# A two-layer decoder on one core: constants loaded inside the first layer's program, and the second layer's rounds reordered

### Which function is being tuned?

```
x = LN(x + linear_attention(x))          # layer 0: 16 heads, squared scores, causal
x = LN(x + cross_attention(x, context))  # 16 heads, RMS-normed q and k
x = LN(x + moe16(x))                     # top 4 of 16 experts in 2 of 4 groups, and 2 shared
x = LN(x + attention(x))                 # layer 1: 16 heads, 4 kv heads, causal softmax
x = LN(x + cross_attention(x, context))  # 32 heads of 8, RMS norm per head
x = LN(x + moe8(x))                      # top 2 of 8 experts
```

### Which lines change?

Four things are done.

- **Constants.** The program that loads them is gone. ACT issues the same 15 transfers at the start of layer0, the head mask `hm16` first and under a semaphore of its own (`fx.head_mask`), then loads its function table. Engines wait for `fx.ready` only where they use constants.
- **Start of layer0.** `load_channels(0)` stands ahead of the 13 other loads. The vectors are turned in `turn_vectors`, called ahead of the variances, and PE and ACT go into the projections at `folded` 2 (weights folded); `folded` 5 is waited for after `inputs(-1, 0)`. POOL sets `V2` to zero after `folded` 2.
- **Rounds of layer1.** `sa_v` stands ahead of the turns of W 2 and 3. `xb_ktr` is copied out by DVE instead of ACT. ACT copies `xb_qtr` ahead of its exponentials 2 and 3. AV waits for the copies of W 2 and 3 in its middle. `past` is multiplied in halves of 64 rows, in turn the upper and the lower. Cross scores of tile 0 come in two parts with `sa_otr` between, whose two tiles are turned, copied and projected one by one (`ot_done`).
- **DVE and POOL in these rounds.** DVE copies `xb_ktr` and `sa_v` out ahead of the attention's outputs and takes the third norm's moments after them; POOL splits the four fetches round `norm_root`.

```
@@ SP, layer0
+                load_channels(0)
                 for i, n in enumerate(("qb", "kb", "nq", "nk")):
...
-                load_channels(0)
                 load_context(0)
@@ POOL, layer0
                 nc.gpsimd.memset(V[:], 0.0).then_inc(zeroed, 1)
+                pool.wait_ge(folded, 2)
                 nc.gpsimd.memset(V2[:], 0.0).then_inc(zeroed, 1)
@@ ACT, layer0
-                act.wait_ge(fx.ready, fx.READY)
-                act.wait_ge(folded, 5)
-                act.wait_ge(zeroed, 3)
+                act.dma_start(fx.hm16[:], io["hm16"]).then_inc(fx.head_mask, 16)
+                for dst, src in ((fx.ident, io["ident"]), (fx.neghalf, io["neghalf"]), (fx.cmask, io["cmask"]),
...
+                    act.dma_start(dst[:], src).then_inc(fx.ready, 16)
+                nc.scalar.preload_act_table_set("natural_log_exp_and_others")
+                act.wait_ge(folded, 2)
...
                 inputs(-1, 0)
+                act.wait_ge(folded, 5)
@@ PE, layer0
-                pe.wait_ge(folded, 5)
+                pe.wait_ge(folded, 2)
+                def turn_vectors():
+                    pe.wait_ge(fx.ready, fx.READY)
+                    pe.wait_ge(ld_n, NLOADS)
...
                         if name == "la_var":
+                            if i < 0:
+                                turn_vectors()
                             variance_steps(g, lambda t: None)
@@ layer1, order of the banks
         uses += [("xb_qtr", j), ("xb_ktr", j)] * has(j)
+        uses += [("sa_v", i + 1)] * has(i + 1)
         uses += [("xb_out", i - 2)] * has(i - 2)
-        uses += [("sa_v", i + 1)] * has(i + 1)
...
-    emptier = {"sa_v": "D", "sa_out": "D", "xb_out": "D", "r1_logit": "D"}
+    emptier = {"xb_ktr": "D", "sa_v": "D", "sa_out": "D", "xb_out": "D", "r1_logit": "D"}
@@ POOL, layer1
+                    late = 0 <= i < TILES - EARLY
+                    if late:
+                        fetch(EARLY + i, range(TOP0 // 2))
                     if has(i - 2):
                         norm_root(2, i - 2)
-                    if 0 <= i < TILES - EARLY:
-                        fetch(EARLY + i)
                     if NORMED <= i + 2 < PAIRS:
                         norm_root(0, i + 2)
+                    if late:
+                        fetch(EARLY + i, range(TOP0 // 2, TOP0))
@@ ACT, layer1
+                        for t in range(2):
+                            nc.scalar.activation(OT[:, :, t * P:(t + 1) * P],
...
+                                                 ACT.Copy).then_inc(ot_done.sem, 1)
+                        act.wait_ge(ot_done.sem, ot_done.at(i, 1))
+                        act.sem_inc(pj.emptied["A"], 1)
                     if has(j):
-                        cross_exps(j, 0, (1, 2, 3))
+                        cross_exps(j, 0, range(RG))
@@ DVE, layer1 (one_hot is 1 where column and row agree modulo 64)
-                nc.vector.tensor_copy(one_hot[:], fx.ident[:]).then_inc(masked, 1)
+                for a in range(2):
+                    last = nc.vector.tensor_tensor(one_hot[:, a * SEQ:(a + 1) * SEQ], fx.ident[:, 0:SEQ],
+                                                   fx.ident[:, SEQ:P], ALU.add)
+                last.then_inc(masked, 1)
...
+                    if has(j):
+                        use = ("xb_ktr", j)
+                        pj.wait_full(dve, use)
+                        nc.vector.tensor_copy(KT[:].rearrange("p m (t q) -> p t m q", t=2),
...
+                    if has(i - 2):
+                        pj.wait_emptied(dve, ("xb_out", i - 2))
+                        moments(2, i - 2)
@@ PE, layer1
-                            nc.tensor.matmul(SB[r][:].rearrange("p (c k) -> p c k", k=SEQ), one_hot[:],
-                                             past[:].unsqueeze(1).broadcast_to([P, 8, SEQ]), start=True, stop=False)
+                            half = slice(r % 2 * SEQ, (r % 2 + 1) * SEQ)
+                            nc.tensor.matmul(SB[r][:].rearrange("p (c k) -> p c k", k=SEQ), one_hot[half, :],
+                                             past[half, :].unsqueeze(1).broadcast_to([SEQ, 8, SEQ]), start=True, stop=False)
...
-                        pe.wait_ge(pt_used.sem, pt_used.at(i, RG - 1))
+                        pe.wait_ge(pt_used.sem, pt_used.at(i, 1))
...
+                                if (t, m) == (0, 0) and r >= 2:
+                                    pe.wait_ge(pt_used.sem, pt_used.at(i, r))
```

More of the change, by code:

```diff
@@ L848, in _ @@
                 inputs(-1, 0)
+                pe.wait_ge(folded, 5)
                 for i in range(ROUNDS):
@@ L2053, in _ @@
                     if has(i - 2):
-                        apply(2, i - 2)
+                        use = ("xb_out", i - 2)
+                        pj.wait_full(dve, use)
+                        for t in range(2):
+                            x = X[:, 2 * (i - 2) + t, :].rearrange("p (n a d) -> p a n d", a=2, d=D32)
+                            last = nc.vector.tensor_tensor(
+                                x, pj.bank(use)[:, t * DIM:(t + 1) * DIM].rearrange("p (a n d) -> p a n d", a=2, d=D32),
+                                x, ALU.add)
+                        last.then_inc(pj.emptied["D"], 1)
+                    if has(i):
+                        outputs(i, lo_full, lo_done, own_order, den, H16, D16)
+                    if has(i - 2):
+                        pj.wait_emptied(dve, ("xb_out", i - 2))
+                        moments(2, i - 2)
                     if NORMED <= i + 2 < PAIRS:
@@ L2171, in _ @@
                         turn_pair(("xb_ktr", j), KV[:, j % 2, 0])
+                    if has(i + 1):
+                        use = ("sa_v", i + 1)
+                        pj.before_fill(pe, use)
+                        for c in range(2 * PER):
+                            for m in range(KC):
+                                for a in range(2):
+                                    last = nc.tensor.matmul(pj.bank(use)[a * SEQ:(a + 1) * SEQ, c * SEQ:(c + 1) * SEQ],
+                                                            XT[:, m, c * SEQ:(c + 1) * SEQ], wv[:, m, :],
+                                                            start=m == 0, stop=m == KC - 1)
+                        last.then_inc(pj.full, 1)
                     if has(i):
@@ L2215, in _ @@
                             pe.wait_ge(x_used.sem, x_used.at(j - 1, 2 * RG - 1))
-                        cross_scores(j, 0)
+                        cross_scores(j, 0, (0,))
+                    if has(i):
+                        use = ("sa_otr", i)
+                        pj.before_fill(pe, use)
+                        for t in range(2):
+                            pe.wait_ge(lo_done.sem, lo_done.at(i, t))
+                            for m in range(KC):
+                                at = (2 * t + m) * P
+                                last = nc.tensor.transpose(pj.bank(use)[:, at:at + P], O[:, t, m * P:(m + 1) * P], fx.ident[:])
+                        last.then_inc(pj.full, 1)
+                    if has(j):
+                        cross_scores(j, 0, (1,))
                     if i == PAIRS + 1:
@@ L2227, in _ @@
                     if has(i):
-                        pe.wait_ge(lo_done.sem, lo_done.at(i, 1))
-                        turn_pair(("sa_otr", i), O)
-                        pj.wait_emptied(pe, ("sa_otr", i))
-                        tokens(("sa_out", i), OT, 0, wo)
+                        use = ("sa_out", i)
+                        pj.before_fill(pe, use)
+                        for t in range(2):
+                            pe.wait_ge(ot_done.sem, ot_done.at(i, t))
+                            last = product(nc, pj.bank(use)[:, t * DIM:(t + 1) * DIM], chunks(OT, t),
+                                           [wo[:, m, :] for m in range(KC)])
+                        last.then_inc(pj.full, 1)
                     if has(i - 2):
```

89 lines of the change are left out of this document (32 added, 57 removed).

### What did one profiled run look like?

How to read it: one execution, slowest core, us unless ns; L and a number is a source line. 1 busy time by engine, 2 the same in 40 slices (tenths; PEclk the granted TensorE clock), 3 DMA queues, 4 the chain that set the end, 5 groups by cost and what they waited for, 6 DMA issues and landing times. The chain is left out here.

```text
span 1199.7 us, 29092 instructions
## 1 busy us (share of the span) xinstructions
PE 1078.3 (90%) x10278; PEld 839.5 (70%) x10279; DVE 481.3 (40%) x1268; ACT 500.4 (42%) x1301; POOL 443.9 (37%) x565
## 2 busy tenths in 40 slices
PE   5888988889798999999979999988569999999997
PEld 2456666756445777777657777866339899999997
DVE  2355565755482233333355666652591000000422
ACT  1525546445432333333245666563213333333332
POOL 2023121311147887778447563321134100200533
PEclk9999999999999999999999999999679999999999
DMA  6059839031093465655281110000066645655672
GB/s 200 19 180 360 295 106 317 2 99 54 13 323 120 164 197 157 191 153 153 88 333 37 38 37 26 31 3 2 8 225 221 210 150 185 205 165 173 212 238 84
DMA packets 116522, 173.19 MB, mean 144 GB/s; under 512 B 17440, under 2 KB 94096, under 8 KB 114960
## 3 DMA queue, kind: packets, MB, share of 16 engines
q1 hardware_dynamic: 89936, 128.46, 33.1%
q0 software_dynamic: 9696, 26.75, 6.9%
q10 hardware_dynamic: 16784, 16.49, 4.1%
HBM read 105.07 MB, written 65.27 MB: 142 GB/s over the span
## 5 line engine op out<-in xcount | busy, mean ns | idle before, releaser
L2613 PE MATMUL bank<-m_XGT,m_w 128*128 128x128 f32 x1248 | 148.6, 279 | 0.0
L2613 PEld LDWEIGHTS bank<-m_XGT,m_w 128*128 128x128 f32 x1248 | 145.7, 195 | 0.7 <-issue 0.6
L2627 PE MATMUL bank<-w,m_HT 128*128 x624 | 141.0, 379 | 0.0
L2627 PEld LDWEIGHTS bank<-w,m_HT 128*128 128x128 f32 x624 | 115.8, 190 | 14.0
L2445 ACT ACTIVATE m_HT<-bank,m_b 128x128 f32<-128x128 f32 x312 | 89.0, 368 | 82.5 <-PE bank L2613 82.5
L1622 PE MATMUL bank<-m_W,m_XGT 128*128 x316 | 107.5, 463 | 0.0
L2405 POOL DMA_INDIRECT m_GA<-ys,r_pos x32 | 31.7, 991 | 129.9 <-SPq L2360 120.9
L1479 ACT ACTIVATE m_XGT<-bank 128x256 f32<-128x256 f32 x79 | 30.3, 383 | 118.4 <-DVE m_US L1566 117.7
L1236 POOL DMA_INDIRECT GA<-ys,r_pos x64 | 64.3, 1005 | 30.8 <-issue 19.7
L1558 DVE TENSOR_TENSOR m_H<-bank,m_SG 128x176 f32<-128x176 f32 x79 | 27.0, 341 | 120.5 <-ACT m_SG L1483 120.5
L1416 POOL DMA_INDIRECT xs<-X,r_pos x64 | 63.7, 996 | 26.8 <-issue 14.6
(11 more groups left out here) (379 smaller groups left out, 2242.3 us busy)
## 6 DMA issues: line engine op xcount, KB each, us to landing
m_w<-in_m_w SPq DMA_DIRECT2D x35, 1024.0 KB, 5.4
xs<-zeros SPq DMA_DIRECT2D x1, 10112.0 KB, 34.1
ys<-zeros SPq DMA_DIRECT2D x1, 10112.0 KB, 34.4
ys<-m_US ACTq DMA_DIRECT2D x79, 128.0 KB
m_GS<-xs SPq DMA_DIRECT2D x72, 128.0 KB, 2.2
w<-in_m_w SPq DMA_DIRECT2D x8, 1024.0 KB, 14.3
m_W<-in_w SPq DMA_DIRECT2D x2, 2816.0 KB, 12.8
xs<-zeros SPq DMA_DIRECT2D x1, 4992.0 KB, 19.9
```

Of the source, the lines that this page charges most:

```text
L2613: last = nc.tensor.matmul(BU[i][:, c * P:(c + 1) * P], w1[:, b, m, lo:lo + P], XGT[:, b % 2, m * P:(m + 1) * P], start=m == 0, stop=m == K ...
L2627: last = nc.tensor.matmul(BY[b % 2][:, 0:DIM], HT[:, b % 2, c, :], w2[:, bass.ds(e, 1), c, :], start=c == 0, stop=c == CH - 1)
```

### What were the times without the change?

| what | value |
|---|---|
| median of three runs | 1203.18 us (1201.13 to 1203.66) |
| the profiled execution's own time | 1201.52 us |
| its span in the trace | 1199.7 us |
| PE busy | 1078.3 us, 90% |
| DVE, ACT, POOL busy | 481.3, 500.4, 443.9 us |
| the first program (constants) | the first 8.3 us |
| layer1 | about 599 to 854 us |

### What happened to the run time?

Faster: a run takes 1.7% less time than it did.

The changed kernel takes 1180.4 us (median of 8 runs, 1178.55 to 1183.01); beside it the kernel before took 1201.08 (8 runs, 1195.35 to 1203.66). The ratio is 0.9831, with an interval of 0.9811 to 0.9850: 20.3 us less, between 18.0 and 22.7. The profiled execution took 1179.11, its span is 1177.3, against 1199.7 before: 22.4 less. The forecast was 1180.8, from 1203.18 less 22.4.

A forecast was written before the change was run, and what follows sets the result against it. PE was taken as the bound, with idle time per round and a start that nothing hides. Start 14.15 plus layer1 8.25 gave 22.4 us off the median 1203.18, so 1180.8; range 1177 to 1188.

The forecast's parts named there:

- (c): Start: from the fold's end to the projections 3.52 us pass; only a semaphore hop of 0.12 stays, saving 3.40.
- (d): Start: ACT's first copy comes sooner after the projections begin, as these run at full speed, saving 1.67 us.
- (e): Start: the function table load moves under ACT's wait, saving 1.30 us.
- (b): Start: PE's fold no longer waits for `gcentre` on DVE, as POOL zeroes later, saving 0.19 us.
- rival 3: Start: the constants' transfers run beside the weights and delay them by 3.8 us, giving 1184.6; chance 0.09.
- The mask: Full round: `past` in two overlapping row halves saves 0.43 less 0.18 for two shape changes, 0.25 us.
- the first rival: Layer1: every change of shape costs PE a whole tail of 0.17, the mask saves 0.09, giving 1183.1; chance 0.14.
- Up to AV: Full round: `sa_v` fills PE's wait ahead of the last turn of W, so AV starts 0.88 us earlier.
- rival 4: Layer1: waits for ACT's query copy drop PE to half speed in rounds 1 to 6, giving 1211.6; chance 0.03.
- AV to the projection: Full round: after DVE's second output only two turns are left, so 4.40 us becomes 3.82, gaining 0.58.
- The third norm: Full round: DVE takes its moments after the outputs, a new PE wait of 0.23 us ahead of `r1_xtr`.
- Round 1: Layer1's round 1: its end hangs on ACT's cross exponentials; a gain of 1.0 us.

The follow-up runs named there:

- e1: Only the hunks of layer0's start and the constants applied to the kernel before, layer1 unchanged: 1186.11 us, ratio 0.9883.
- e9: The changed kernel without the table load ahead of ACT's wait for the folded weights: 1182.1 us (two runs), ratio 0.9853 against the kernel before.
- e7: The changed kernel with the vectors turned ahead of the projections again, behind the wait for the 13 loads: 1189.12 us, ratio 0.9888 against the kernel before.
- e3: The changed kernel with the mask as one product of 128 rows again: 1179.59 us, ratio 0.9833 against the kernel before.
- e6: The changed kernel with the values `sa_v` behind `xb_out` again: 1186.2 us, ratio 0.9877 against the kernel before.
- e11: The changed kernel with four spare products in PE's wait of 3.83 at the end of round 0: 1176.97 us, ratio 0.9811 against the kernel before.
- e2: Only the hunks of layer1 applied to the kernel before, its start and constants program unchanged: 1194.34 us, ratio 0.9953.
- e10: The changed kernel with PE and ACT waiting for DVE's cast of `past` only where they use it, not at layer1's start: 1176.7 us, ratio 0.9813 against the kernel before.

### Why the prediction held, and where it did not

**The time** came out 0.4 from the forecast, partly by chance: the gain is 20.3 by the ratio, not 22.4, and the kernel before had a median of 1201.08 in the larger set of runs. In the trace the sum of 22.4 came out only because scatter of 2.3 outside the changed stages stood in for what layer1 did not give.

**The start: right in its sum.** 14.0 by e1 and 14.70 by the trace, for 14.15. Terms (c), (d) and (e) hold: 3.57 for 3.40 of (c) (11.88 less 8.31), 2.82 for 2.97 of (d) and (e) together (14.70 less 11.88), with the full speed that was assumed, behind an idle time of 0.98, and the table load's 1.28 (e9). Two sizes were off. Term (b), 0.19, was 0.73 (8.31 less 7.58). And the last of the 13 loads landed at 16.5 (issued at 9.54, 7.0 on the way), not 14.5: the delay that rival 3 feared was there, though the runs don't show whether the constants or `xT` make it. It cost nothing because the vectors' wait had moved; without that move the start would have taken some 7 to 8.6 us more (e7). The 3.40 of term (c) was thus the gain against the old start, not the worth of the move in the new one.

**The mask: mis-sized**, 0.13 for 0.25 (e3). If the halves themselves take 0.43, the two changes of shape cost 0.30, not the 0.18 of the forecast; the first rival had 0.34, a tail of 0.17 for each. So the price of a change is nearer to that rival's. The Trainium skill's page "TensorEngine Tiling (Array Packing)", section "Tiling Modes", says that a change of tiling mode drains the array; the 0.30 agrees with it.

**Up to AV: right**, 0.77 for 0.88, and of that the mask explains 0.13. `sa_v` in the exponentials' wait is the core of the full round's gain (e6). PE's wait for the query's copy, for which rival 4 counted 0.4, was 0.25.

**AV to the projection: the wrong bound.** The forecast went by DVE and ACT, 3.82. Their chain is done in time; PE's own list takes 3.96 (2.06, 0.62, 0.64, 0.64) with no wait. Splitting the scores costs 0.21 (1.26 for 1.05), which fits two more changes of shape. The gain was 0.44, not 0.58.

**The third norm: no wait**, where 0.23 was forecast. DVE's last step ends at 685.51, the projection at 685.56; the row:

```profile
684.77 0.74 DVE L2005 TENSOR_SCALAR X<-X,l_mv,l_rs 128x256 f32<-128x256 f32 x2 [0.25 <-POOL l_rs L1796]
```

The cover is 0.05 thick. The misses of the full round have opposite signs: 0.77 + 0.44 - 0.05 is 1.16, for 0.88 + 0.58 - 0.23, or 1.23; 5.81 in five rounds for 6.15.

**Round 1: the step that failed.** Forecast +1.0, measured -0.61. Three things were missed. The clock: after the wait of 3.8 it fell earlier in round 1's work than before, which cost 0.82 up to the scores (6.12 for 5.30), and e11, which fills that wait, gains 2.6. How much of this loss is due to the shorter round 0 stays open: with the changed rounds round 1 took 27.09 to 27.42 in five profiles but 26.21 in e9, with those of before 26.58 and 26.59. AV: 0.64 is gained from the scores to its start, but it takes 0.49 longer, as it waits for ACT's last copy of W. And ACT's exponentials: all four of cross tile 0 stand behind the copies of `sa_otr` now, PE waits 0.39 for them ahead of the cross scores of tile 1, and from the projection to those scores it takes 2.36, before 1.92. So AV's start to the projection takes as long as before (4.39 for 4.40), 0.44 is given back behind the projection, and from its scores to its end the round gained 0.21 (21.07 for 21.28), whatever the clock did ahead of them: 21.07 to 21.09 also in e9 and e11.

**Rounds 0 and 7**: 1.11 for 1.3 and -0.11 for -0.2. Round 0's gain is all ahead of AV (AV at 9.46 for 10.57); the split gave it nothing (4.35 from AV to the projection, 4.29 before).

**Layer1** thus gave 5.5 in the trace (its first turn to its last product, 252.41 to 246.93) and 5.6 by e2, for 8.25, below the forecast's own end of 6.0; the scatter of 1.68 ahead of it and 0.54 behind it, with 0.55 more from the start, filled the sum up again.

### What carries over to other kernels?

A total that agrees says little: set the traces side by side by stage, and try each half alone, before believing the terms. When waits are filled with moved work, the bound passes to the engine that was filled, so its own shape changes (about 0.15 each in the mask here) and its clock after the waits that are left become the next terms. Look at the first microseconds of every program: a constant that one engine prepares may hold all the others, though they need it only later.

### What did the runs show that was not expected?

- PE's wait of 3.8 us at the end of round 0 costs another 1.6 to 2.9 behind it, by the half clock (5.13 to 6.34 to round 1's scores, 3.49 when it is filled). Where in round 1 the clock falls differs between runs of the same layer1 (e9 against the changed kernel).
- DVE's cast of a 128x64 tile took 1.50 while POOL zeroed, ending at 584.80, with POOL's zeroing at 584.75; DVE's `gcentre` took 2.94 in the kernel before, to 15.77, again to the end of POOL's zeroing (15.69), and 0.29 in the changed kernel, when POOL was quiet. POOL had started first both times (582.84 against 583.30, 11.97 against 12.83). The Trainium skill's page "SBUF — State Buffer", section "SBUF: two separate sides", says that GpSimd and DVE, in some of DVE's modes, share a port pair, which the one that starts first holds for its whole instruction. The rows agree. That the wait sat at layer1's entry on the path was worth 4.5 (e10).
- From `la_v` to layer1 the same code took 564.1 to 568.7 us in different profiles, more than most single terms of this forecast.
